# Dummy TensorE products that read zeros on both sides, in a four-layer network on eight cores

### What does this kernel compute?

```python
x = x + layernorm(f(layernorm(x)))
# f, in this order:
# L0 mixer:   RMS norm, linear scan over the sequence, RMS norm, SiLU MLP 128-256-128
# L0 experts: 8 experts + 1 shared, top 2, clipped gated activation
# L1 mixer:   causal latent attention, then local attention (window 32), 16 heads of 8
# L1 experts: two blocks of attention + 8 experts (512 wide, GELU), top 2
#             (routed by token in the first, by the mean of the sequence in the second)
# L2 mixer:   local attention with a pairwise mix of heads;  L2 experts: 8 linear experts, top 2
# L3 mixer:   gated slot attention (two scans);  L3 experts: bf16 experts, top 2, + shared
```

### Which lines change?

A new buffer of 128 x 128 float32, `nil`, is cleared first thing by GpSimd and read as 128 x 256 bf16. All dummy products take their weights and their moving side from it, 512 columns each by reading its 256 columns twice; a count of one is now one such product everywhere. At the start there are 9 of them in place of 17 narrow ones. The packed weights of the first expert layer lose two constants (136 columns), one of which is replaced by the new buffer where it was read.

```diff
-    "l0_experts": ("iota8", "zeros", "L0f_gate", "L0f_gb", "L0f_b1", ...),
+    "l0_experts": ("L0f_gate", "L0f_gb", "L0f_b1", ...),
...
-WARM_LOAD, WARM_SCAN, WARM_STATS_MADE, WARM_WEIGHTS, WARM_RETURNED = 17, 10, 3, 4, 3
+WARM_LOAD, WARM_SCAN, WARM_STATS_MADE, WARM_WEIGHTS, WARM_RETURNED = 9, 10, 3, 4, 3
...
-        self.ident_halves = self.w["ident"][:].bitcast(BF16)
+        self.nil = sb("nil", [P, P])
+        self.nil_bf = self.nil[:].bitcast(BF16)
...
     def keep_warm(self, pe, count, bank=7):
-        if "masks" in self.warm:
-            for i in range(count):
-                pe.matmul(self.PS[:, bank, :], self.ident_bf[:], self.masks[:, 0:512].bitcast(BF16), start=True, stop=True)
-        else:
-            for i in range(2 * count):
-                pe.matmul(self.PS[:, bank, 0:TOK], self.ident_halves[:, 0:P], self.ident_halves, start=True, stop=True)
+        for i in range(count):
+            pe.matmul(self.PS[:, bank, :].rearrange("p (a c) -> p a c", a=2), self.nil_bf[:, 0:P], bc(self.nil_bf.unsqueeze(1), [P, 2, 2 * P]), start=True, stop=True)
...
             pe.wait_ge(cleared, 1)
-            ones = net.vflat[:, 0:P].bitcast(BF16)
-            for i in range(WARM_LOAD):
-                pe.matmul(net.PS[:, 7, 0:TOK], ones[:, 0:P], ones, start=True, stop=True)
+            net.keep_warm(pe, WARM_LOAD)
...
+            pool.memset(net.nil[:], 0.0).then_inc(cleared, 1)
             pool.memset(net.vflat[:], 1.0).then_inc(cleared, 1)
             pool.memset(net.cw[:], 1.0).then_inc(cleared, 1)
             pool.memset(net.turned[:], 0.0).then_inc(cleared, 1)
-            pool.wait_ge(cleared, 3)
+            pool.wait_ge(cleared, 4)
...
-            net.ends["pool"] = (cleared, 2)
+            net.ends["pool"] = (cleared, 3)
...
-        last = dve.tensor_scalar(net.hmb[:, b, :], net.w["zeros"][:], net.hm[:, b:b + 1], None, ALU.add)
+        last = dve.tensor_scalar(net.hmb[:, b, :], net.nil[:], net.hm[:, b:b + 1], None, ALU.add)
```

More of the change, by code:

```diff
@@ L49 @@
     "l0_mixer": ("L0a_fc", "L0a_proj"),
-    "l0_experts": ("iota8", "zeros", "L0f_gate", "L0f_gb", "L0f_b1", "L0f_b3", "L0f_w1", "L0f_w3", "L0f_w2", "L0f_b2"),
+    "l0_experts": ("L0f_gate", "L0f_gb", "L0f_b1", "L0f_b3", "L0f_w1", "L0f_w3", "L0f_w2", "L0f_b2"),
     "l1_mixer": ("L1a_n1", "L1a_n2", "cosG", "sinG", "cosL", "sinL", "g_wq", "g_down", "g_up", "g_wo", "l_wqkv", "l_wo"),
```

### What did one profiled run look like?

How to read it: one execution, slowest core, us unless ns; L and a number is a source line. 1 busy time by engine, 2 the same in 40 slices (tenths; PEclk the granted TensorE clock), 3 DMA queues, 4 the chain that set the end, 5 groups by cost and what they waited for, 6 DMA issues and landing times.

```text
span 347.2 us, 7875 instructions; the slowest of 8 cores (345.8 to 347.2 us)
## 1 busy us (share of the span) xinstructions
PE 310.4 (89%) x3228; PEld 207.3 (60%) x3228; DVE 195.6 (56%) x598; ACT 150.6 (43%) x262; POOL 16.3 (5%) x34
## 2 busy tenths in 40 slices
PE   7889979999989998999989888999989799997983
PEld 4577755654636555998655364555437587684562
DVE  4467985437176545122564636743684895964433
ACT  5435441653631455545326280334235782421442
POOL 3001210000000004000000000000003000000100
PEclk9999998999999999999999999999999999999998
DMA  8999999000000000000000000000000000000000
GB/s 182 279 336 334 335 340 320 7 2 0 2 0 3 2 2 0 3 0 0 2 2 0 3 0 0 2 2 2 1 1 2 5 2 2 2 7 0 2 0 15
DMA packets 2307, 19.07 MB, mean 55 GB/s; under 512 B 224, under 2 KB 992, under 8 KB 1376
## 3 DMA queue, kind: packets, MB, share of 16 engines
q1 hardware_dynamic: 2272, 18.58, 16.8%
HBM read 18.45 MB, written 0.13 MB: 54 GB/s over the span
## 4 chain that ended last, share of the span: by engine, by line
PE 67%; DVE 22%; ACT 5%; issue 4%; DMA 1%; DVEq 0%; ACTq 0%; SPq 0%
PE PS L309 9%; PE PS L1346 5%; PE PS L1367 4%; PE PS L1127 4%; PE PS L1093 3%; PE PS L1137 3%; PE PS L312 2%; PE PS L1105 2%; PE PS L1017 2%; PE PS L1725 2%; DVE turned L1237 2%; DVE stats L411 2%; PE PS L1154 2%; DVE qk L1241 1%; PE PS L1163 1%
## 5 line engine op out<-in xcount | busy, mean ns | idle before, releaser
L309 PE MATMUL PS<-masks 128*128 128x512 bf16 x245 | 64.2, 385 | 5.3 <-DVE mv L414 1.6
L309 PEld LDWEIGHTS PS<-masks 128*128 128x128 bf16 x245 | 22.2, 102 | 34.5 <-DVE mv L414 6.6
L159 ACT ACT_TABLE_LOAD x32 | 41.1, 1283 | 1.3 <-PEq L2440 0.7
L1223 ACT ACTIVATE big<-PS 128x1536 f32<-128x1536 f32 (+4 forms) x25 | 26.7, 1092 | 33.3 <-PE PS L1127 33.3
L1093 PE MATMUL PS<-masks 128*128 128x256 bf16 (+1 forms) x128 | 24.4, 285 | 3.0 <-DVE qk L1241 1.5
L1237 DVE TENSOR_REDUCE turned<-PS 128x4 f32<-128x512 f32 (+2 forms) x24 | 20.3, 887 | 10.1 <-PE PS L1105 10.1
L489 ACT ACTIVATE sd<-mv 128x2 f32<-128x2 f32 x18 | 3.7, 204 | 37.7 <-DVE mv L414 31.0
L1093 PEld LDWEIGHTS PS<-masks 128*128 128x128 bf16 x128 | 11.2, 97 | 13.6 <-DVE qk L1241 5.5
L1401 ACT ACTIVATE big<-PS,w_l_attend 128x256 f32<-128x256 f32 x32 | 13.7, 478 | 10.5 <-PE PS L1367 10.5
L1127 PE MATMUL PS<-qk 32*128 32x128 f32 (+2 forms) x320 | 17.4, 331 | 0.0
L312 PE MATMUL PS<-w_first 128*128 128x256 bf16 x96 | 14.7, 306 | 2.4 <-DVE Y L592 0.6
(11 more groups left out here) (352 smaller groups left out, 562.2 us busy)
## 6 DMA issues: line engine op xcount, KB each, us to landing
w_l_up<-in_l_up SPq DMA_DIRECT2D x2, 2048.0 KB, 32.7
w_l_down<-in_l_down SPq DMA_DIRECT2D x2, 2048.0 KB, 38.4
w_l_experts<-in_l_experts SPq DMA_DIRECT2D x1, 3038.0 KB, 14.9
w_l<-in_l SPq DMA_DIRECT2D x1, 2993.5 KB, 54.3
w_l_attend<-in_l_attend SPq DMA_DIRECT2D x1, 1724.0 KB, 22.0
w_l_mixer<-in_l_mixer SPq DMA_DIRECT2D x1, 912.0 KB, 46.5
w_l_mixer<-in_l_mixer SPq DMA_DIRECT2D x1, 529.0 KB, 16.2
w_l_mixer<-in_l_mixer SPq DMA_DIRECT2D x1, 256.0 KB, 4.2
```

The lines of the kernel that those rows point to most:

```text
L159: act.preload_act_table(func)
L309: pe.matmul(self.PS[:, bank, :], self.ident_bf[:], self.masks[:, 0:512].bitcast(BF16), start=True, stop=True)
L1223: act.activation(ex[g % 2][:, :, c0:c1], PS[:, base:base + 4, c0:c1], ACT.Exp, scale=scale).then_inc(exp_ready, 1)
```

### What were the times without the change?

| | before |
|---|---|
| median of 3 runs | 365.0 us |
| lowest and highest | 349.77 and 366.5 us |
| profiled execution, its own time | 349.03 us |
| its span, slowest core | 347.2 us (345.8 to 347.2 over the cores) |
| mean granted TensorE clock by core | 0.990 to 0.996 |
| TensorE products, busy | 310.4 us (89%), 3228 |
| TensorE weight loads, busy | 207.3 us (60%) |
| VectorE / ScalarE / GpSimd, busy | 195.6 / 150.6 / 16.3 us |
| chain that ended last, by engine | PE 67%, DVE 22%, ACT 5%, issue 4% |
| dummy products on that chain | 9% of the span (wide), 2% (narrow) |

### Faster or slower?

The kernel now needs 1.3% more time.

| | before | after |
|---|---|---|
| runs (10 each), median | 350.42 us | 362.14 us |
| lowest and highest | 349.26 and 377.1 us | 352.13 and 369.38 us |
| profiled execution, its own time | 349.03 us | 353.55 us |
| span, slowest core (range of the cores) | 347.2 us (345.8 to 347.2) | 351.7 us (349.1 to 351.7) |
| mean span of the eight cores | 346.5 us | 349.8 us |

The ratio of after to before is 1.0129, with a 95% interval of 1.0075 to 1.0183: slower, by about 4.5 us. The medians of the table lie further apart because some executions of either kernel ran with a lower granted clock on some cores; the ratio leaves those out.

What follows compares the result with a forecast made beforehand. TensorE was taken to bound the kernel only in part, dummy products filling its waits for VectorE and ScalarE. Merged narrow products gave -0.6 us, wide ones and start 0: 349.0 us predicted from 349.03, range 345.5 to 354.0.

Steps and rivals of the forecast that it cites:

- Wide dummy products: The 245 wide dummy products, busy 64.2 us, keep number, columns, weight load and data type; no difference in duration, 0 us.
- Narrow ones merged: The 96 narrow dummy products become 48 pairs, saving at most 1.2 us, perhaps half on the chain: -0.6 us.
- Start: Nine wide products at the start add at most 0.2 us, fitting the gap before the first transposition: 0 us.
- Smaller group of weights: The weights shrink by 136 columns in some 6,000, about 0.2 us of transfer that nothing waits for.
- With full clock there is nothing for quieter operands to win back: Granted clock already full nearly everywhere in an execution like the profiled one, 349.03 us, so zeros gain nothing there.
- full nearly everywhere: The granted clock before the change, read as full except for a dip to 0.72 and then 0.76.
- the dip near 50 us: Clock fall to 0.72, then 0.76, after TensorE was busy 0.69 of 2 us; priced at 1.5 us.
- The way to slower: Zeros no longer count as work for the clock: 1.5 us in some 25 dummy stretches, 37 us; slower had chance 0.06.
- Zeros might make the longer times rarer: Two of three timed executions took 365.0 and 366.5 us; zeros might make these rarer; faster had chance 0.19.

### Why was the prediction wrong?

The prediction was 349.0 us, no change beyond 2%, between 345.5 and 354.0, with a sum of -0.6 us. Measured was 1.3% slower (ratio 1.0129, 1.0075 to 1.0183), 353.55 us in the profiled execution against 349.03.

**The main cause.** The change has 56 TensorE products fewer (48 by merging pairs, 8 at the start), all in the first 52 us. TensorE's instructions arrive in blocks of 256, a weight load and a product for each of 128 products, and every edge behind the change moved by 56 products. One edge came to lie behind the 186th of the 224 small "pair products" of the L3 mixer (32 rows by 64 columns). TensorE went on there only 2.4 to 2.8 us after a 16 KB packet of the instruction queue had come, and runs through 128 of these small products in about 1.85 us (130 of them took 1.89). In the slowest core the packet came 0.86 us before the 186th product ended, so TensorE stood still for 1.54 us, and for 1.54 to 1.83 us over all cores; with the old placement the edge lay behind the 130th and cost 0 to 0.46 us. A wait of 1.49 us for VectorE followed, and with both the granted clock fell from 2.4 to 1.2 GHz between 270 and 280 us in every core. The stretch from the first pair product to the first product with the mask as moving side grew from 11.30 to 14.60 us in the mean of eight cores, 3.30 us, and the mean span by 3.29 us. The proof is in five runs: zeros with the old number of products, 0.9998 (0.9981 to 1.0015); the identity, ones and masks with the new number, 1.0065, with the break after the 186th product; the old kernel with 72 tiny products more, which is 128 less 56, 1.0091 (1.0060 to 1.0121), with the same break; the new kernel with 56 tiny products added in its first 6 us, 0.9995, with the break gone back to the 130th; and the new kernel beside it, 1.0066.

The Trainium skill, "Runtime: NRT & Kernel Launch", section "Instruction fetch mechanics", says that instruction memory is refilled in 16 KiB blocks of 256 instructions and that crossing an edge is mostly hidden. The size of the block and the period of 256 agree with these traces (25 packets, 0.41 MB; 56 products fewer and 72 more give the same edge). Hidden it was with the old placement, to 0 to 0.46 us, and not with the new one, 1.54 us in the slowest core.

Why the old placement is nearly free shows in when the packet comes. Before, it came 0.3 to 0.6 us ahead of the first pair product in all eight cores, so that most of the 2.4 us had other work and 130 small products to cover it; after, it came 1.3 to 1.8 us behind the first pair product, in the midst of them. What sets the moment at which the packet is sent for is not shown.

**Point by point.**

- *Wide dummy products: same duration with zeros, 0 us.* Right. Zeros with the old number of products took 0.9998 of the time of before.
- *Narrow ones merged: -0.6 us on the chain.* The size was nearly nothing: four wide ones take 1.04 us, eight narrow ones took 1.05. The step of the prediction that failed is what this one left out. It counted the columns and the time of the 48 merged pairs, and not that every product is also two instructions, which shift all that follow in the stream. That term was +3.3 us per core.
- *Start: 0 us.* Right. The nine products end at 5.02 us, and the first transposition starts at 5.62, when VectorE is done (5.43 before, also on VectorE).
- *Smaller group of weights: nothing waits for it.* Right as far as the two traces show: the slowest core of either starts the pair products at 266.7 us, and in the mean of eight cores it is 265.6 before and 265.4 after.
- *With full clock there is nothing for quieter operands to win back.* Nothing was won. But "full nearly everywhere" was taken for something that stays so. It rested on TensorE being fed at each place: the new wait took it away. Even the dip near 50 us that the prediction read in the slowest core before is not fixed: it came in five of eight cores before and in two of eight after, the slowest one among them. No run shows why.
- *The way to slower: zeros do not count as work, 386 us.* Wrong in mechanism. It did have about the right price: it took 1.5 us per fall of the clock, and one new fall in every core cost about 1.7 us of the 3.3 (with the second wait filled by six dummy products, the clock stayed in seven of eight cores and the stretch took 12.9 us in place of 14.4 to 14.6).
- *Zeros might make the longer times rarer.* No run shows it: above 360 us were three of ten executions before and five of ten after. On the chips of the experiments the clock was at 0.81 from about 26 to 186 us with zeros as with identity and masks. The Trainium skill, "TensorE: Matmul & The Clock Gate", section "Seeing it yourself", tells of a peak-current limit at 13/16 of the clock (0.81, which agrees) that all-zero operands do not trip; here the real products between the dummy ones carry real data, and the level was reached all the same.

**Why 1.3% once and 0.7% elsewhere.** The metric is the slowest core. In the profiled executions the slowest core grew by 4.5 us against 3.3 in the mean: 3.5 us in the stretch of the pair products and 1.0 us behind it, where a second break of 0.64 us stands at 316 us. In three timed executions of the kernel after, the slowest core stands out further, at 353.0 to 354.9 us with a mean clock of 0.971 to 0.976; these have no trace, and why is open. On the other chips the mean span was 366.9 us for the new kernel and 364.5 for it with 56 products more, 2.4 us apart. The stretch itself differed by 3.0 us there (14.4 against 11.5), but the pair products of the latter began 0.7 us later behind its longer start (283.3 us against 282.6). What makes the size differ beyond that between chips was not settled.

### What carries over to other kernels?

An edit that adds or removes instructions on an engine moves everything behind it in that engine's stream. Where a long run of tiny products uses up 256 instructions in less time than a block takes to come (here about 1.85 us against 2.4 to 2.8), an edge can cost more than 1 us or nearly nothing, by where it lies. Look in the timeline for one group split in two with "issue" as the releaser, at the same product in every core, and shift the edge with a few cheap products at a place where the engine is idle: here 59 tiny ones in place of three wide ones at the start brought the kernel back to 0.9995 of before. Before a small loss is put down to what a change does, run it with the old number of instructions.

### What did the runs show of the hardware that was not expected?

- The wait for instructions shows as "issue", with no semaphore: 1.37 to 2.16 us in all 40 cores of the five traces with the edge behind the 186th product, 0 to 0.74 us in the 24 cores of the three with it behind the 130th.
- Work goes on 2.4 to 2.8 us after the 16 KB packet, before and after the change alike, and in the kernel before with 72 products more.
- Adding 72 products and removing 56 gave the same edge, and 6456 weight loads and products came in 25 packets, so a block is 256 instructions.
- 1.5 us without instructions and 1.5 us of waiting close behind it were followed by half the clock for about 3 to 7 us; filling the second wait kept it full in seven of eight cores.
